# Perceiver block on one core: the low part of the rows' last 63 columns on GpSimd, key weights issued first, own keys' norm in the drain, and another order of the fill

**Profiler page.** The page is one execution under the profiler, slowest core; times in us unless marked ns, Lnnn a source line. Parts: engine busy times, 40 slices in busy tenths (PEclk is TensorE's granted clock), DMA queues, the critical chain, the costliest instruction groups (busy, mean ns, idle before and its releaser), DMA issues. The chain is left out here.

```text
span 360.0 us, 9018 instructions
## 1 busy us (share of the span) xinstructions
PE 351.3 (98%) x2762; PEld 309.7 (86%) x2762; DVE 266.5 (74%) x785; ACT 293.0 (81%) x563; POOL 221.5 (62%) x187
## 2 busy tenths in 40 slices
PE   7989999999999999999999999999999999999996
PEld 7768888888888888888888888888888778998996
DVE  6797888888988888988888988889864333343854
ACT  3669889888999888989888998888897745883874
POOL 4597657557557667666566576576565050776475
PEclk9989999999999999999999999999999999999999
DMA  5954543345442355533311111010000000000000
GB/s 159 318 167 140 162 140 96 112 139 161 161 131 78 117 155 160 155 113 93 120 44 44 26 40 44 22 44 23 0 0 0 2 0 2 4 0 2 0 2 15
DMA packets 21733, 28.69 MB, mean 80 GB/s; under 512 B 1474, under 2 KB 17362, under 8 KB 21714
## 3 DMA queue, kind: packets, MB, share of 16 engines
q1 hardware_dynamic: 21248, 28.25, 25.6%
q10 hardware_dynamic: 466, 0.21, 0.2%
HBM read 28.33 MB, written 0.13 MB: 79 GB/s over the span
## 5 line engine op out<-in xcount | busy, mean ns | idle before, releaser
L412 POOL TENSOR_TENSOR k_rs<-k_ms,minus_half 128x8 f32<-128x8 f32 x49 | 88.5, 1806 | 79.6 <-DVE k_ms L765 79.5
L771 DVE TENSOR_TENSOR e_lo<-e_f,e_hi 128x512 fp32r<-128x512 f32 x98 | 67.2, 686 | 9.0 <-ACT e_hi L535 7.4
L528 ACT ACTIVATE e_f<-s_banks,bias 128x512 f32<-128x512 f32 x98 | 66.7, 681 | 6.0 <-PE s_banks L1015 6.0
L535 ACT ACTIVATE e_hi<-e_f 128x512 fp32r<-128x512 f32 x98 | 62.2, 635 | 3.5 <-PE bank L1045 1.4
L759 DVE TENSOR_REDUCE k_ss<-k_sq 128x8 f32<-128x512 f32 x49 | 33.3, 680 | 33.1 <-ACT k_sq L509 33.0
L419 POOL TENSOR_TENSOR kn<-k_sb,k_rs 128x512 f32<-128x512 f32 x49 | 52.4, 1069 | 7.3 <-issue 1.8
L997 PE MATMUL bank<-wk_hi,xT 128*128 128x256 f32 x196 | 53.3, 295 | 0.4 <-ACT kT L520 0.4
L1015 PE MATMUL s_banks<-q,kT 64*128 64x128 f32 x784 | 51.7, 282 | 0.0
L1015 PEld LDWEIGHTS s_banks<-q,kT 64*128 64x128 f32 x784 | 46.6, 190 | 4.4 <-issue 4.2
L997 PE MATMUL bank<-wk_lo,xT 128*128 128x256 f32 x196 | 50.3, 279 | 0.0
L1034 PE MATMUL bank<-e_hi,x_hl 128*128 128x512 f32 x98 | 43.0, 439 | 0.0
(11 more groups left out here) (182 smaller groups left out, 774.1 us busy)
## 6 DMA issues: line engine op xcount, KB each, us to landing
x_in<-in_ctx SPq DMA_DIRECT2D x49, 192.0 KB, 2.4
w<-in_L_attn_W SPq DMA_DIRECT2D x8, 1024.0 KB, 6.2
w<-in_L_ffn_W SPq DMA_DIRECT2D x8, 1024.0 KB, 5.8
w<-in_wkvT SPq DMA_DIRECT2D x2, 256.0 KB, 4.5
w<-in_wlkvT SPq DMA_DIRECT2D x1, 512.0 KB, 5.4
w<-in_wqT SPq DMA_DIRECT2D x1, 256.0 KB, 2.7
woT<-in_woT SPq DMA_DIRECT2D x1, 256.0 KB, 5.6
x_nat<-in_x SPq DMA_DIRECT2D x1, 128.0 KB, 2.5
```

The costliest lines, as they stand in the source:

```text
L412: gp.tensor_tensor(k_rs[:], k_ms[:], minus_half[:, 0:2 * H], ALU.pow).then_inc(k_rs_ready, 1)
L528: act.activation(e_f32[:, j].rearrange("p (a n) -> p a n", a=2), s_banks[:, 2 * (r % 2):2 * (r % 2) + 2, j * 2 * P:(j + 1) * 2 * P], ACT.E ...
L535: act.activation(e_hi[:, j], e_f32[:, j], ACT.Copy).then_inc(e_hi_ready, 1)
L771: dve.tensor_tensor(e_lo[:, j], e_f32[:, j], e_hi[:, j].bitcast(F32), ALU.subtract).then_inc(e_split, 1)
```

**Old kernel.**

| what | value |
|---|---|
| median of 3 runs | 358.33 us (358.32 to 358.43) |
| the profiled execution's own time | 361.83 us |
| its span in the trace | 360.0 us |
| busy share: TensorE, weight load, VectorE, ScalarE, GpSimd | 98, 86, 74, 81, 62% |
| TensorE busy and granted clock, 20 to 30 us | 8.38 of 10 us, 0.83 |
| TensorE busy and granted clock, 30 to 265 us | all of it, 1.00 |
| VectorE, ScalarE, GpSimd busy, 60 to 120 us | 51.6, 53.6, 39.1 of 60 us |

**Computes.**

```python
def xattn(x, latents, mask, ...):          # x: 12544 context rows x 192, latents: 128 x 256
    xn, ln = layernorm(x), layernorm(latents)
    q = ln @ Wq.T
    kv = concat([xn @ Wkv.T, ln @ Wlkv.T], axis=1)   # 12544 context keys, then 128 own keys
    k, v = kv[..., :256], kv[..., 256:]              # 4 heads of 64
    attn = softmax(where(mask, (rmsnorm(q) * SCALE) @ rmsnorm(k).T, -big))
    return (attn @ v) @ Wo.T + bo
x = x + xattn(context, layernorm(x), ...)
x = x + top1_of_8_experts(layernorm(x))              # 256 -> 512 -> 256, relu
x = x + top2_of_8_experts(x_normed)                  # the same sizes
```

**Modification.** The subtraction that gives the low part of columns 128 to 190 of each row goes from VectorE to GpSimd, with a semaphore of its own that TensorE's row transposes and the next normalisation wait for. The key half of `wkvT` gets a tile of its own, loaded by the first DMA of ScalarE's queue; the value half and rows 2 and 3 are issued ahead of the query weights, and `bo`, `b2` at the end of the set-up loads on SyncE's queue. The own keys' square, mean and norm go from the fill into the drain. The calls of the fill stand in another order on all four engines, with one warm-up matmul fewer.

```diff
-WARM_UP = 10
+WARM_UP = 9
...
+            act.dma_start(wkT, t["wkvT"].rearrange("c p n -> p c n")[:, :, 0:DL]).then_inc(w_loaded["wkT"], 16)
             act.dma_start(cols[:], t["columns"]).then_inc(cols_loaded, 16)
...
# SyncE
             load(0, 0)
-            load_half("wkT", slice(0, DL))
             load(1, 1)
             sp.wait_ge(w_loaded["wkT"], 16)
+            load_wv()
+            load(2, 2)
             load_w("wqT", wqT)
-            load(2, 2)
-            load_half("wvT", slice(DL, 2 * DL))
+            load(3, 3)
             load_w("wlkvT", wlkvT)
-            load(3, 3)
             load_w("woT", woT)
...
# GpSimd
+            def low_rows_end(i, r):
+                if 0 <= r < NP:
+                    gp.wait_ge(x_hi_ready, i + 1)
+                    both = x_hl[:, r % KEEP]
+                    gp.tensor_tensor(both[:, :, DC:DC + CX - 1], xh[:, r % 2, :, P:ONE],
+                                     both[:, :, P:ONE].bitcast(F32), ALU.subtract).then_inc(x_end_split, 1)
...
             def two_pairs(p, r):
                 rows_rstd(p + 1, r + 1)
                 keys_rstd(p - 1, r - 1)
+                low_rows_end(p + 1, r + 1)
                 keys_normed(p - 1, r - 1)
                 rows_rstd(p + 2, r + 2)
                 keys_rstd(p, r)
+                low_rows_end(p + 2, r + 2)
                 keys_normed(p, r)
...
# VectorE, low_rows
-                    dve.tensor_tensor(both[:, :, A_LO], xh[:, r % 2, :, 0:P], both[:, :, A_HI].bitcast(F32), ALU.subtract)
-                    dve.tensor_tensor(both[:, :, DC:DC + CX - 1], xh[:, r % 2, :, P:ONE],
-                                      both[:, :, P:ONE].bitcast(F32), ALU.subtract).then_inc(x_split, 1)
+                    dve.tensor_tensor(both[:, :, A_LO], xh[:, r % 2, :, 0:P], both[:, :, A_HI].bitcast(F32), ALU.subtract).then_inc(x_split, 1)
...
# VectorE, drain
+                low_probs(p - 3, p - 3, 0)
+                dve.wait_ge(qk_squared, 2)
+                mean_square(1, own_sq)
+                low_probs(p - 3, p - 3, 1)
+                dve.wait_ge(rstd_ready, 4)
+                dve.wait_ge(qk_ready, 2)
+                heads_normed(own_k[:], 1).then_inc(own_k_normed, 1)
...
# TensorE, rows_T
                     pe.wait_ge(x_split, i + 1)
+                    pe.wait_ge(x_end_split, i + 1)
...
# TensorE, fill
+            pe.wait_ge(w_loaded["wvT"], 16)
+            mapped(bank[7][:, 0:DL], bank[7][:, DL:2 * DL], wvT).then_inc(wv_in_psum, 1)
+            pe.wait_ge(prep_done, 1)
+            keys(0, 0)
+            rows_T(1, 1)
             pe.wait_ge(latT_ready, 1)
             pe.wait_ge(w_loaded["wqT"], 16)
             for c in range(CL):
                 last = pe.matmul(bank[1][:, 0:DL], latT[:, c], wqT[:, c], start=(c == 0), stop=(c == CL - 1))
             last.then_inc(qkv_in_psum, 1)
-            pe.wait_ge(prep_done, 1)
-            keys(0, 0)
-            rows_T(1, 1)
-            pe.wait_ge(w_loaded["wvT"], 16)
-            mapped(bank[7][:, 0:DL], bank[7][:, DL:2 * DL], slice(DL, 2 * DL)).then_inc(wv_in_psum, 1)
             keys(1, 1)
...
```

More of the change, by code:

```diff
@@ L136, in perceiver_block @@
         wlkvT = prep(CL, 2 * DL)
-        wkvT = prep(2, 2 * DL)
+        wkT, wvT = prep(2, DL), prep(2, DL)
         pattern = prep(2, P)
@@ L154, in perceiver_block @@
         q_rows = prep(1, DL)[:, 0]
-        qk_sq = prep(2, DL)
+        q_sq = prep(1, DL)[:, 0]
         v_own = sb("v_own", [P, H, DH + 1])
@@ L196, in perceiver_block @@
         oT = after[:, 4 * DL:5 * DL].rearrange("p (c n) -> p c n", c=CL)
+        own_sq = o_sb
         wgtT = after[0:E, 5 * DL:5 * DL + P]
@@ L227, in perceiver_block @@
         cols_loaded = sem("cols_loaded")
+        tail_loaded = sem("tail_loaded")
         experts_loaded = [sem(f"experts_loaded{l}") for l in range(2)]
@@ L266, in perceiver_block @@
         x_split = sem("x_split")
+        x_end_split = sem("x_end_split")
         x_stats_ready = sem("x_stats_ready")
@@ L320, in perceiver_block @@
         ctx_rows = t["ctx_768"][0].rearrange("(p a j) d -> a p j d", p=P, j=2)
-        SMALL = 5
+        SMALL = 2
+        LATE = 3
         block = ctx.enter_context(nc.Block())
@@ L337, in load_w, with load_wv @@
                 sp.dma_start(dst[:], t[name].rearrange("(c p) n -> p c n", p=P)).then_inc(w_loaded[name], 16)
-            def load_half(name, part):
-                sp.dma_start(wkvT[:, :, part], t["wkvT"].rearrange("c p n -> p c n")[:, :, part]).then_inc(w_loaded[name], 16)
+            def load_wv():
+                sp.dma_start(wvT, t["wkvT"].rearrange("c p n -> p c n")[:, :, DL:2 * DL]).then_inc(w_loaded["wvT"], 16)
             load(0, 0)
-            load_half("wkT", slice(0, DL))
             load(1, 1)
             sp.wait_ge(w_loaded["wkT"], 16)
+            load_wv()
+            load(2, 2)
             load_w("wqT", wqT)
-            load(2, 2)
-            load_half("wvT", slice(DL, 2 * DL))
+            load(3, 3)
             load_w("wlkvT", wlkvT)
-            load(3, 3)
             load_w("woT", woT)
+            sp.dma_start(bo_rows, t["L0_xattn_bo"].rearrange("(a n) -> a n", a=1).broadcast_to([P, DL])).then_inc(tail_loaded, 16)
+            for l, n in enumerate(("attn", "ffn")):
+                sp.dma_start(b2[l][:], t[f"L0_{n}_b2"]).then_inc(tail_loaded, 16)
             for n, (l, src, dst) in enumerate(((0, t["L0_attn_W1"], w1[0]), (0, t["L0_attn_W2"], w2[0]),
@@ L357, in _ @@
                 if dst is w2[1]:
-                    sp.wait_ge(own_k_normed, 1)
+                    sp.wait_ge(q_in_psum, 1)
+                    sp.wait_ge(bias_ready, 1)
+                    sp.wait_ge(x_biased, 1)
                 with sp.Fori(0, 4 // QUARTERS) as turn:
@@ L442, in _ @@
             gp.tensor_scalar(q_gain[:, 1:2], q_gain[:, 0:1], SCALE, None, ALU.mult).then_inc(gain_ready, 1)
+            gp.wait_ge(small_loaded, 16 * SMALL)
+            gp.tensor_scalar(mask_f, mask_u8[:], MASKED, -MASKED, ALU.mult, ALU.add).then_inc(pool_step, 1)
+            rows_rstd(0, 0)
+            power(2, 0, 1)
+            low_rows_end(0, 0)
+            rows_rstd(1, 1)
             rows_rstd(2, 2)
-            power(3, 0, H)
+            low_rows_end(1, 1)
+            rows_rstd(3, 3)
+            low_rows_end(2, 2)
             keys_rstd(0, 0)
             keys_normed(0, 0)
-            rows_rstd(3, 3)
+            power(3, 0, H)
             keys_rstd(1, 1)
+            low_rows_end(3, 3)
+            keys_normed(1, 1)
             rows_rstd(4, 4)
-            keys_normed(1, 1)
             gp.wait_ge(amax_ready, 1)
             gp.tensor_scalar(shift[:, 0:1], amax[:], -SCALE * DH, SAFE, ALU.mult, ALU.add).then_inc(pool_step, 1)
-            gp.wait_ge(pool_step, 2)
+            gp.wait_ge(pool_step, 3)
             gp.tensor_scalar(shift[:, 1:2], shift[:, 0:1], 0.0, None, ALU.min).then_inc(pool_step, 1)
-            gp.wait_ge(small_loaded, 16 * SMALL)
-            gp.tensor_scalar(mask_f, mask_u8[:], MASKED, -MASKED, ALU.mult, ALU.add).then_inc(pool_step, 1)
             gp.wait_ge(pool_step, 4)
             gp.tensor_tensor(bias[:], mask_f, shift[:, 1:2].broadcast_to([P, NT]), ALU.add).then_inc(bias_ready, 1)
+            rows_rstd(5, 5)
+            low_rows_end(4, 4)
             keys_rstd(2, 2)
             keys_normed(2, 2)
-            rows_rstd(5, 5)
-            power(4, H, 2 * H)
+            low_rows_end(5, 5)
             keys_rstd(3, 3)
             keys_normed(3, 3)
+            gp.wait_ge(tail_loaded, 16 * LATE)
+            gp.wait_ge(x_normed, 1)
+            gp.tensor_tensor(x_nat[:], x_nat[:], bo_rows, ALU.add).then_inc(x_biased, 1)
             run_pairs(gp, two_pairs, FIRST, loop_end(KEEP), DRAIN + 2, KEEP)
+            power(4, H, 2 * H)
             def split_w2(first, end):
@@ L485, in _ @@
         def _(act):
+            act.dma_start(wkT, t["wkvT"].rearrange("c p n -> p c n")[:, :, 0:DL]).then_inc(w_loaded["wkT"], 16)
             act.dma_start(cols[:], t["columns"]).then_inc(cols_loaded, 16)
             act.dma_start(mask_u8[:], t["mask_BxS2_bk0"][0].rearrange("(p a) -> p a", p=P)).then_inc(small_loaded, 16)
-            act.dma_start(bo_rows, t["L0_xattn_bo"].rearrange("(a n) -> a n", a=1).broadcast_to([P, DL])).then_inc(small_loaded, 16)
             act.dma_start(bg_row[:], t["L0_attn_bg"].rearrange("(a n) -> a n", a=1)).then_inc(small_loaded, 16)
-            for l, n in enumerate(("attn", "ffn")):
-                act.dma_start(b2[l][:], t[f"L0_{n}_b2"]).then_inc(small_loaded, 16)
             def high_rows(i, r):
@@ L559, in drain @@
                 keys_T(p - 2, p - 2)
+                act.wait_ge(qk_ready, 2)
+                act.activation(own_sq, own_k[:], ACT.Square).then_inc(qk_squared, 1)
                 for j in range(2):
@@ L563, in drain @@
                 keys_T(p - 1, p - 1)
-                act.wait_ge(own_kT_in_psum, 1)
-                act.wait_ge(k_summed, NP)
```

(139 more changed lines are left out.)

**Outcome.** Change in run time: +2.5%.

The change makes the kernel slower: 367.45 us (367.22 to 367.68, 4 runs) against 358.38 us before. The ratio is 1.0248, 95% interval 1.0218 to 1.0279. The prediction was 356.0 us with a range of 353.2 to 360.5 us.

What follows compares the result with a forecast made beforehand. TensorE was taken to bound the kernel, its loop matmuls without gaps, so only the fill could give: -2.7 us fill, 0 drain, +0.4 us loop make -2.3 us, 356.0 us, range 353.2 to 360.5 us.

Steps and rivals of the forecast that it cites:

- the fill would give 2.7 us: Fill: first key product about 1.2 us earlier, plus 1.5 us from half of a later pause and slow stretch.
- the loop would lose 0.4 us: Loop: GpSimd's subtraction delays TensorE's row load; 0.02 us added for each of 22 passes.
- about 0.35 us late: Loop: subtraction behind the keys' power ends at about 127.05 us, while TensorE loads the next rows at 126.71 us.
- only in part: Loop: one wait feeds the next only partly, so 0.02 us a pass was added for the 0.35 us lateness.
- The subtraction itself: Loop: VectorE's 0.28 us subtraction becomes about 0.42 us on GpSimd, judged from its 0.38 us 128x98 bias sum.
- The way to the slower side: Loop: every pass pays 0.35 us in full, 7.7 us against 2.7 us gained, 363.3 us; slower by over 0.2%: 0.25.
- VectorE's relief: Fill: the new order spreads VectorE's work around pair 3's pause and slow score matmuls, counted at 1.5 us.
- The first product: Fill: with key weights' DMA issued first and one 0.46 us warm-up matmul fewer, it begins about 1.2 us earlier.
- The slow stretch: Fill: 16 score matmuls at 0.83 clock, 2.08 us instead of 1.16; half of it and the pause before, 1.5 us.
- The drain: Drain: it holds the same TensorE work and its own-key norm has slack, so 0 us.

**Why the prediction was wrong.**

It said that the fill would give 2.7 us, that the loop would lose 0.4 us, and that the kernel would end at 356.0 us. It took 367.45 us, 9.1 us more than before. The main cause is the subtraction of the rows' last columns on GpSimd. With it alone put back on VectorE the kernel took 358.11 us, so it costs 9.3 us, about half of it in the loop and half ahead of it. All the rest of the change together is worth at most about half a per cent (ratio to the kernel before 0.9972, 0.9948 to 0.9996).

**The loop: right mechanism, size wrong by ten.** The prediction saw that GpSimd's subtraction would stand behind the power of the keys (the reciprocal root of their mean squares) and reach TensorE's row transposes about 0.35 us late in one of the two places of a pass. It then let one such wait pass on "only in part" and added 0.02 us a pass. That step failed. Measured, a pass went from 10.90 to 11.10 us, 0.20 us in every one, 4.4 us in 22; in each, TensorE's weight load stood 0.40 us or more before these transposes. The subtraction itself was sized well (0.43 us measured, 0.42 us estimated). The same subtraction put into the loop alone, with the old fill, gave 11.12 us a pass and 363.11 us. With VectorE's mean of the keys' squares taken about a microsecond earlier in the pass, the same work took 10.97 us a pass and 363.57 us. So most of it is the length of the chain from the mean over the power and the subtraction to the transposes, against the matmuls that TensorE has in between. There was next to no slack at this place before: the power ended at 126.61 us and the transposes loaded at 126.71 us, without needing it. The change made them need it. How far one late transpose is made up by the next should have been followed once around the pass; instead it was guessed.

The way to the slower side that the prediction named, 0.35 us in full in each pass and 363.3 us, was the right one for the loop, given too little weight, though it took a pass for 0.15 us worse than it was. Even that time fell short, since it left the fill as a gain.

**The fill: wrong sign.** The prediction counted on VectorE's relief and didn't follow GpSimd's queue. By the start of the loop's first group of 32 score matmuls, the fill took 43.25 us after the change, 38.00 us with the same order and the subtraction on VectorE, and 38.48 us with the old fill and the subtraction on GpSimd in the loop alone. So it lost some 4.8 us where 2.7 us were to be won, and the new order without the subtraction won about 0.5 us. In the new order two subtractions stand in front of a power of the keys. GpSimd stood 2.33 and 1.83 us before them, for ScalarE's rounded rows, while the means that it was to take next had been ready for up to 1.84 us. The Trainium skill, "PSUM — Partial Sum Buffer", section "Engine vs sequencer instructions", says that the queues of ScalarE, VectorE and GpSimd are strictly first in, first out. The trace agrees: the power of pair 0 started at 17.77 us, right behind the subtraction, with its mean there at 15.93 us. With only these two calls moved behind the powers, the kernel took 364.95 us instead of 367.45 us. Another 1.06 us was TensorE's pause at 41 us for the first subtraction of the loop, behind a power of 1.93 us.

**The first product: 0.11 us earlier instead of 1.2 us.** The trace before named the key weights' DMA as what ended the wait, and the prediction took the whole wait away. Just behind it stood ScalarE's set-up (the scaling of the maps and the rounding of the identity), done at 5.97 us before. With the key weights first in ScalarE's queue the columns came later, ScalarE waited 0.86 us for them and was done at 6.35 us. TensorE stood 1.19 us for that.

**The slow stretch: not in the time that was to be beaten.** The prediction counted half of a pause and of a stretch at half the granted clock, 1.5 us. The profiled execution had taken 361.83 us while the timed ones took 358.33 us; that was in the table. In another trace with the same fill the pause came again, 1.35 us, and the score matmuls behind it ran at their full speed (1.16 us for 16). Time that isn't in the median can't be won from it. It need not be that one execution's alone: of 13 more of the kernel before, 7 had a mean granted clock of 0.995, as the profiled one had, and took 359.7 to 361.8 us, the other 6, at 0.999 or more, 358.0 to 358.5 us; of 10 with the new order and the subtraction on VectorE none was below 0.999. What brings the stretch on, and whether the new order keeps it away, isn't shown.

**The drain: right.** Moving the own keys' norm there cost next to nothing: from the start of the score matmuls that open the last full pass to the end it took 89.2 us before and 89.4 us after.

Not settled: with the two calls behind the powers and VectorE's mean earlier in each pass, both at once, the kernel took 361.64 us, so the subtraction still costs 3.5 us on GpSimd. Against the trace with the subtraction on VectorE, about 1.75 us of it lie in 21 passes and 1.95 us ahead of them. What makes it up wasn't separated by a run. In the trace with only the two calls moved, TensorE stood before row transposes four times up to the first pass, 1.85 us in all, each time until a subtraction of GpSimd had ended; with the subtraction on VectorE it stood once for the low part, 0.45 us. In the trace after the change the keys of the first pair end 1.3 us later than with the subtraction on VectorE as TensorE's first products are slower, which the subtraction can't have caused; the trace before has them too, and how often timed runs have them isn't known. They need not count in full: with the two calls moved, a trace with fast first products and one with slow ones reached the loop's first group of score matmuls at 39.83 and 39.95 us.

**What to carry to other kernels.**

Work that is moved to an engine with idle time takes a place in that engine's queue. Look at what stands behind it there and at what it waits for itself. Before you send a small operation to a half idle engine in a pipelined loop, add up the chain that it joins and compare that with the bottleneck's own work in between; if the slack is smaller than the operation, count the difference in every pass until you have followed it around. Check that the profiled execution takes the time of the timed ones before you count on anything in it.

**What the hardware showed that was not expected.**

The power on 8 columns, one fixed operation, takes 1.64 us in one place of the pass and 2.01 us in the other. In the slow place VectorE had begun a subtraction with two inputs in SBUF just before, from 127.28 to 127.97 us, and the power was issued at 127.45 us. With the loop's order changed, VectorE's subtraction of the probabilities took 1.53 us instead of 0.69 us when the norm of GpSimd had begun 0.24 us earlier. The Trainium skill, "SBUF — State Buffer", section "Who interferes with whom", says that a VectorE operation with two SBUF inputs and a GpSimd operation that reads SBUF exclude each other, and that the one issued second waits. These two places agree with it in direction; no run here took the overlap away by itself. A third doesn't: in the trace before, a power ran from 119.13 to 120.77 us, and VectorE's subtraction of 256 columns, begun at 119.94 us with both inputs in SBUF, took 0.42 us, where the median of all 49 is 0.41 us. So that power did not hold VectorE up.

The products of the key weights took 1.06 us for two matmuls in the traces before and after the change and 0.59 us in the trace with the subtraction put back. The granted clock reads 1.00 in the 2 us stretches of the slower cases too, so a matmul's own duration is the better witness there.
